# Routing in five groups instead of four, gates and loads at other places, and first scores between the two spreadings

## The chip, the cores and the metric

One core of one Trainium2 chip. The metric is the device time of one launch in microseconds (us).

## The reference

Input x is 2 sequences of 2048 tokens, 256 wide. A tanh recurrence over the normalised rows is added to x. Then comes the part that the change touches, an attention whose values are mixed from experts:

```
q = x@Wq, k = x@Wk                      (8 heads of 64)
gl_v = x@Ws                             (8 heads x 5 experts)
wv = topk_mask(gl_v, 2) * sigmoid(gl_v)
xv = x@Wv                               (5 experts of 64, shared by the heads)
v = sum_e wv[head, e] * xv[e]
attn = softmax(q k^T / 8) v
out = sum_e topk_mask(x@Wd, 2)[head, e] * attn @ Wo[e]
```

All in float32; x in the last part is a layer norm of the sum, and `out` is added to that sum.

## The kernel before, in words

Rows lie 128 tokens to a tile, 16 tiles j for each of the two sequences. Order is written out by hand: each engine runs its own program, and counters (semaphores) tie them.

**The routing stage.** TensorE goes through j = 0 to 15. For each j it turns the normalised rows (L891) and multiplies those of tile j-1 by the joint weight of values and expert logits (`token_products`, L989), one product for each sequence. ScalarE's `tokens` copies each product out of PSUM three ways: exp of the gate logits (L1195), the logits (L1197), and 320 value columns to `tok_sb`, a ring of four (L1201). SyncE stores each of them to DRAM (L421) and, behind the stores of j = 5, 7, 9, 11, 13 and 15, reads back two tiles of sequence 0 at a time (`load_values(0)` to `(5)`, L363); two more come behind the loop. A load waits for GpSimd to be done with the buffer three loads before.

The top 2 of 5 experts are found by ranks, four tiles at a time (j0 = 0, 4, 8, 12). VectorE's `compare(j0)` (L708) makes four arrays `above[d]`, one for each distance d between experts; it waits for all tokens of the four tiles and until the ranks before are counted, since `above` is one buffer. GpSimd's `count_ranks(j0)` (L482) adds and subtracts each into `rank`, eight instructions. VectorE's `sigmoids` (L712, and a reciprocal, L713) and `choose` (L719, L720, which counts up `gates_ready`) then make gates. GpSimd's `values(t, part)` multiplies loaded values by gates (L506, two instructions) and adds experts (L513, L519, L522) into `v_sb`. Its order is ranks(0), values 0 and 1, ranks(4), values 2 and 3, ranks(8), values 4 and 5, and in the main loop ranks(12) first.

Beside this, TensorE already multiplies queries by keys for the maxima of the softmax: `maximum(m)`, m = 0 to 15 for the first unit, into the one buffer `mx_ps` (L797). VectorE reduces each (L602), so product m+1 waits for reduction m. m = 0 to 8 stand beside j = 5 to 13, m = 9 and 10 both beside j = 14, m = 11 beside j = 15, the last four behind the last token products. VectorE's hand-written order between them is:

```
compare(0); m0 sigmoids(0) m1 choose(0) m2 m3 compare(4)
m4 sigmoids(4) m5 choose(4) m6 m7 compare(8)
m8 sigmoids(8) m9 choose(8) m10 ... m15, shift; compare(12)
```

**The main loop.** 32 units of 16 steps, two steps a block. A unit begins with a shift (the negative maxima): for unit 0 TensorE spreads it over partitions in two halves (`spread_shift(0, s_pair[0])`, then `s_pair[1]`, L806, 16 products in all), and ScalarE's `shift_over(0)` copies the second to `shift_t` (L1123). Each step: ScalarE seeds a score bank with the shift (L1117), TensorE adds the scores (L818), ScalarE takes the exponential (L1089), TensorE multiplies by values (L830), VectorE sums the lower half of the probabilities (L630) and GpSimd the upper half (L562). Products of steps 12 to 15 need values 6 and 7, which GpSimd mixes at steps 8 to 15 once the last gates are known. `sigmoids(12)` stands at g = 4 on VectorE and `choose(12)` at g = 8. Of the first scores, step 0 goes straight onto the first spread half and step 1 waits for `shift_over(0)`.

Of the kernel before, what the change touches and what calls it, by code (L numbers as in the profile page):

```python
# [8 lines left out]
ALU = mybir.AluOpType  # L9
# [15 lines left out]
JT = T // P  # L25
# [28 lines left out]
HALVES = (slice(0, DH), slice(DH, P))  # L54

# [89 lines left out]
def layer(nc, x, wi_t, wh_t, bi, bh, wq, wk, w_tok, wo, out):  # L147
# [5 lines left out]
    with ExitStack() as ctx:  # L153
# [191 lines left out]
        with nc.Block() as block:  # L345

            @block.sync
            def _(sp):
# [65 lines left out]
                for j in range(JT):  # L414
                    if j in (2, 4):
                        store_rows1(1 + j // 2)
                    if j == 5:
                        sp.wait_ge(back, L)
                    for t in (B * j, B * j + 1):
                        sp.wait_ge(tok_out, 3 * t + 3)  # L420
                        sp.dma_start(xv_dram[t % B, t // B], tok_sb[:, t % TOKBUF, :]).then_inc(xv_stored[t % TOKBUF], 16)  # L421
                    if j >= 5 and j % 2:
                        load_values((j - 5) // 2)
                    if j == 14:
                        sp.dma_start(wo_sb[:, 0:2, :], wo[0:2 * P].rearrange("(c p) d -> p c d", p=P)).then_inc(wo_in, 16)
                        sp.dma_start(wo_sb[DH:P, 2, :], wo[2 * P:XV]).then_inc(wo_in, 16)
# [33 lines left out]
            def _(pool):  # L460
# [14 lines left out]

                def count_ranks(j0):

                    rk = rank[:, :, j0:j0 + 4].rearrange("p c j g e -> p c (j g) e")
                    for d in range(1, E):
                        pool.wait_ge(compared, j0 + d)  # L480
                        for to, operation in ((rk[:, :, :, 0:E - d], ALU.add), (rk[:, :, :, d:E], ALU.subtract)):
                            ins = e.tensor_tensor(to, to, above[d], operation)  # L482
                            links[0] += 1
                            ins.then_inc(rank_link, 1)
                            pool.wait_ge(rank_link, links[0])
                    e.sem_inc(ranked, 1)
# [7 lines left out]
                def values(t, part):  # L494
# [4 lines left out]
                    if part == 0:  # L499
# [3 lines left out]
                        if p == 0:  # L503
                            pool.wait_ge(gates_ready, n // 2 + 1)
                        for j in range(2):
# [65 lines left out]
                e.memset(wo_sb[0:DH, 2, :], 0.0).then_inc(consts, 1)  # L571
                for t in range(6):
                    if t % 2 == 0:
                        count_ranks(2 * t)
                    for part in range(4):
                        values(t, part)
                for g in range(STEPS + BLOCK):
                    p, s = divmod(g, PAIR)
                    u, j = divmod(g, UNIT)
                    if g >= BLOCK:  # L580
                        add_high(g - BLOCK)
                    if u == 0:
                        if j == 0:
                            count_ranks(12)
                        if j >= 8:
                            values(4 + j // 4, j % 4)
                    elif u <= NU - NCH and j < 8:
                        values(((u - 1) // NCH + 1) * (JT // 2) + 2 * ((u - 1) % NCH) + j // 4, j % 4)
                    if 9 <= j <= 14 and u:
                        mix(u - 1, (j - 9) // 3, (j - 9) % 3)  # L590
# [5 lines left out]
            def _(eng):  # L596
# [35 lines left out]
                def inverse(u):  # L632
                    p, c = divmod(u, NCH)
                    b, hp = divmod(p, PAIRS)
                    eng.wait_ge(sums_turned, u + 1)
                    v.reciprocal(inv[:], columns_bank(u)[:].rearrange("p (i h n) -> p i h n", i=4, h=2)[:, :, :, 0]
                                 ).then_inc(inv_known, 1)
                    eng.wait_ge(inv_known, u + 1)
                    if u:
                        eng.wait_ge(o_mixed, 2 * u)  # L640
                    else:
                        eng.wait_ge(gates_ready, JT // 4)
                    v.tensor_tensor(chosen[:], gates[:, B + b, 4 * c:4 * c + 4, 2 * hp:2 * hp + 2, :],
                                    inv[:].unsqueeze(3).to_broadcast([P, 4, 2, E]), ALU.mult).then_inc(inv_ready, 1)
# [55 lines left out]

                def compare(j0):

                    eng.wait_ge(tok_out, 3 * B * (j0 + 4))
                    if j0:
                        eng.wait_ge(ranked, j0 // 4)
                    lg = logit[:, :, j0:j0 + 4].rearrange("p c j g e -> p c (j g) e")
                    for d in range(1, E):
                        v.tensor_tensor(above[d], lg[:, :, :, d:E], lg[:, :, :, 0:E - d], ALU.is_gt).then_inc(compared, 1)  # L708

                def sigmoids(j0):  # L710
                    w = gates[:, 0:B, j0:j0 + 4].rearrange("p c j g e -> p c (j g e)")
                    link(v.tensor_scalar(w, w, 1.0, None, ALU.add))  # L712
                    link(v.reciprocal(w, w))  # L713

                def choose(j0):

                    eng.wait_ge(ranked, j0 // 4 + 1)
                    top, to = [a[:, :, j0:j0 + 4].rearrange("p c j g e -> p c (j g e)") for a in (rank, gates)]
                    link(v.tensor_scalar(to[:, B:], top[:, B:], SEL - 0.5, None, ALU.is_lt))  # L719
# [12 lines left out]
                compare(0)  # L732
                for m in range(UNIT):
                    maximum(m)
                    if m < 12 and m % 4 == 0:
                        sigmoids(m)
                    elif m < 12 and m % 4 == 1:
                        choose(m - 1)
                    elif m in (3, 7):
                        compare(m + 1)  # L740
                compare(12)
                for g in range(0, STEPS + BLOCK, BLOCK):
# [10 lines left out]
                    for m in ahead[1:]:  # L753
                        maximum(m)
                    if g == 4:
                        sigmoids(12)
                    elif g == 8:
                        choose(12)
                inverse(NU - 1)
# [4 lines left out]
            def _(pe):  # L764
# [260 lines left out]
                pe.wait_ge(tok_out, 3 * B * JT)  # L1025
                spread_shift(0, s_pair[0])
                spread_shift(0, s_pair[1]).then_inc(shift_turned, 1)
                for g in range(0, STEPS, BLOCK):
                    ahead = maxima_in(g)
                    for m in ahead[0:1]:  # L1030
                        maximum(m)
                    for step in (g, g + 1):
                        scores(step)
# [38 lines left out]
            def _(act):  # L1072
# [147 lines left out]
                for b in range(B):  # L1220
                    tokens(B * (JT - 1) + b)
                shift_over(0)
                act.wait_ge(stored, 16 * 4 * B)
                for g in range(0, STEPS, BLOCK):
                    u, j = divmod(g, UNIT)
                    if u and j == 2:
                        outputs_over(u - 1)
                    for step in (g, g + 1):
                        exponential(step)
# [53 lines left out]
```

## Time and profile before

| what | before |
|---|---|
| median of 3 runs (lowest to highest) | 1607.07 us (1605.76 to 1608.0) |
| the profiled execution, its own time | 1606.4 us |
| its span (first to last instruction) | 1604.6 us |
| TensorE busy | 1525.5 us (95%) |
| GpSimd busy | 1314.0 us (82%) |
| ScalarE busy | 1230.7 us (77%) |
| VectorE busy | 1044.2 us (65%) |
| granted TensorE clock, mean | 0.984 |

The shares are means over stages. The recurrence ends near 117 us, the routing stage lies from about 131 to 235 us, and the main loop takes the rest. A granted clock of 1.00 is 2.4 GHz, 0.50 is 1.2 GHz.

### The profile page before, as it was taken

The numbers are of one execution on the slowest core, as the hardware profiler recorded it, in microseconds if no ns is written. First come the engines' busy times: TensorE is split into PE (matmuls) and PEld (weight loads), VectorE is DVE, ScalarE is ACT, GpSimd is POOL, SyncE is SP. The second block draws the span as 40 slices with busy tenths as digits, with TensorE's granted clock in tenths as the row PEclk, the third lists the DMA queues.
The fourth block names the chain that finished last, engine by engine and source line by source line (L and its number), as shares of the span: only waits on it lengthen the run. The fifth ranks groups of instructions, "written<-read, shape, count | busy, mean of one in ns | idle before, by whom it ended". The sixth has DMA issues, their size and how long they took to land.

```text
span 1604.6 us, 23741 instructions
## 1 busy us (share of the span) xinstructions
PE 1525.5 (95%) x7633; PEld 642.9 (40%) x7633; DVE 1044.2 (65%) x1377; ACT 1230.7 (77%) x1551; POOL 1314.0 (82%) x1200
## 2 busy tenths in 40 slices
PE   6989969999999999999999999999999999999997
PEld 5985433333333333333333333333333333333333
DVE  7106447777777777777777776676666677787632
ACT  3324627788888888888888888888888888898883
POOL 1006665989999999999999998888888889998766
PEclk9997979999999999999999999999999999999999
DMA  3005320101111111111111121110211111100112
GB/s 135 0 1 128 106 91 1 40 9 31 30 37 30 31 30 37 30 31 30 37 47 47 47 68 52 52 51 21 81 51 28 37 33 30 31 14 14 34 40 60
DMA packets 79686, 68.39 MB, mean 43 GB/s; under 512 B 34832, under 2 KB 74832, under 8 KB 79056
## 3 DMA queue, kind: packets, MB, share of 16 engines
q1 hardware_dynamic: 79568, 66.94, 14.8%
q8 instruction: 59, 0.97, 0.3%
q14 instruction: 59, 0.48, 0.1%
HBM read 50.55 MB, written 16.37 MB: 42 GB/s over the span
## 4 chain that ended last, share of the span: by engine, by line
PE 79%; ACT 10%; issue 4%; DVE 3%; POOL 3%; DMA 1%; ACTq 0%; SPq 0%; POOLq 0%; DVEq 0%
PE av L830 28%; PE s_ps L818 19%; PE mx_ps L797 9%; ACT probs L1089 9%; PE s_ps L781 7%; PE s_ps L911 3%; PE s_ps L922 3%; PE s_ps L884 2%; PE s_ps L838 2%; PE s_ps L844 2%; PE s_ps L989 2%; DVE tops L602 1%; PE s_ps L870 1%; POOL rank L482 1%; PE mx_ps L884 1%
## 5 line engine op out<-in xcount | busy, mean ns | idle before, releaser
L602 DVE TENSOR_REDUCE tops<-mx_ps 128x2 f32<-128x1024 f32 x512 | 625.1, 1221 | 334.3 <-PE mx_ps L797 331.3
L562 POOL TENSOR_TENSOR sum_hi<-sum_hi,probs 128x512 f32<-128x512 f32 x448 | 572.1, 1277 | 99.1 <-ACT probs L1089 86.4
L1089 ACT ACTIVATE probs<-s_ps 128x1024 f32<-128x1024 f32 x512 | 497.2, 1022 | 154.5 <-PE s_ps L818 94.7
L1117 ACT ACTIVATE s_ps<-shift_t 128x1024 f32<-128x1024 f32 x510 | 515.2, 1024 | 44.9 <-DVE y L651 21.0
L830 PE MATMUL av<-probs,v_sb 128*64 128x512 f32 x2048 | 492.1, 601 | 0.3 <-POOL v_sb L522 0.3
L818 PE MATMUL s_ps<-q_s,k_s 64*128 64x512 f32 x2048 | 490.6, 597 | 1.3 <-ACT s_ps L1117 1.3
L797 PE MATMUL mx_ps<-k_hi,q_hi 64*128 64x512 f32 x1024 | 294.7, 572 | 24.6 <-DVE tops L602 23.6
L630 DVE TENSOR_TENSOR sum_ps<-probs,sum_ps 128x512 f32<-128x512 f32 x416 | 287.2, 690 | 35.5 <-ACT probs L1089 16.1
L818 PEld LDWEIGHTS s_ps<-q_s,k_s 64*128 64x128 f32 x2048 | 180.6, 186 | 157.1 <-ACT s_ps L1117 111.3
L797 PEld LDWEIGHTS mx_ps<-k_hi,q_hi 64*128 64x128 f32 x1024 | 95.9, 184 | 343.8 <-DVE tops L602 233.6
L830 PEld LDWEIGHTS av<-probs,v_sb 128*64 128x64 f32 x2048 | 132.7, 136 | 250.3 <-issue 235.5
L506 POOL TENSOR_TENSOR mixed_v<-xv_c,gates 128x640 f32<-128x640 f32 x128 | 158.6, 1261 | 32.5 <-DMA xv_c<-xv_dram 20.7
L536 POOL TENSOR_TENSOR mixed_o<-o_rows,chosen 128x640 f32<-128x640 f32 x128 | 158.4, 1259 | 8.9 <-ACT o_rows L1141 4.0
L290 POOL TENSOR_TENSOR sm<-st 128x8 f32<-128x8 f32 (+1 forms) x5 | 1.0, 207 | 119.4 <-DVE st L729 118.8
L513 POOL TENSOR_TENSOR mixed_v<-mixed_v 128x512 f32<-128x512 f32 x64 | 82.1, 1283 | 0.5
L547 POOL TENSOR_TENSOR acc<-acc,mixed_o 128x640 f32<-128x640 f32 x48 | 74.3, 1547 | 0.2
L1164 ACT ACTIVATE h_t<-s_ps,bias 128x128 f32 (+1 forms) x96 | 30.1, 364 | 57.6 <-PE s_ps L922 56.6
L542 POOL TENSOR_TENSOR acc<-acc,mixed_o 128x640 f32<-128x640 f32 x48 | 74.1, 1543 | 0.2
L781 PE MATMUL s_ps<-xn_t,w_odd 128*64 128x512 f32 x256 | 62.0, 605 | 2.8
L781 PE MATMUL s_ps<-xn_t,w_even 128*64 128x512 f32 x256 | 62.0, 609 | 2.2
L519 POOL TENSOR_TENSOR v_sb<-mixed_v 128x256 f32<-128x256 f32 x64 | 51.2, 800 | 4.5 <-issue 0.4
L989 PE MATMUL s_ps<-w_tok_sb,xn_t 128*128 128x400 f32 x128 | 52.4, 536 | 0.0
(120 smaller groups left out, 1143.0 us busy)
## 6 DMA issues: line engine op xcount, KB each, us to landing
xv_c<-xv_dram SPq DMA_DIRECT2D x64, 320.0 KB, 3.1
shift_t<-shift_dram SPq DMA_DIRECT2D x29, 512.0 KB, 5.1
xv_dram<-tok_sb SPq DMA_DIRECT2D x32, 160.0 KB, 1.8
x_sb<-x SPq DMA_DIRECT2D x4, 1024.0 KB, 7.5
x_dram<-x_sb SPq DMA_DIRECT2D x8, 512.0 KB, 5.7
x<-x_dram SPq DMA_DIRECT2D x32, 128.0 KB, 2.3
out<-y SPq DMA_DIRECT2D x64, 64.0 KB, 2.1
acc_dram<-acc SPq DMA_DIRECT2D x4, 640.0 KB, 3.5
```

The source lines that it names most:

```text
L506: linked(e.tensor_tensor(mixed_v[:, j], xv_c[t % 3][:, j].unsqueeze(1).to_broadcast([P, 2, E, DH]), gates[:, p // PAIRS, 2 * n + j, p % PA ...
L536: linked(e.tensor_tensor(mixed_o[:, j], o_rows[:, 2 * batch + j].unsqueeze(2).to_broadcast([P, 2, E, DH]), chosen[:, 2 * batch + j].unsque ...
L562: e.tensor_tensor(a, a0, x, ALU.add).then_inc(hi_added, 1)
L602: v.tensor_reduce(tops[:, u % 2, i, c, :], mx_ps[:], AX.X, ALU.max).then_inc(mx_free, 1)
L630: v.tensor_tensor(to[:], x, former, ALU.add).then_inc(lo_added, 1)
L781: ins = mm(bank_of(key)[half, :], w_pair[p % 2][:, k, 0 if what == "k" else 1, half], tokens[:, k, :], start=(k == 0), stop=(k == DC - 1))
L797: ins = mm(mx_ps[:, h, :], q_hi[u % SLOTS][HALVES[h], i * P:(i + 1) * P], k_hi[p % 2][HALVES[h], c * CH:(c + 1) * CH], start=True, stop=True)
L818: mm(s_ps[2 * pair_of(g) + h], k_s[p % 2][HALVES[h], j * P:(j + 1) * P], q_s[u % SLOTS][HALVES[h], :], start=False, stop=True, skip_group_ ...
L830: ins = mm(av[HALVES[h], :], v_sb[p % 2][:, j, h, :], probs[g % PBUF][:, h, :], start=(j == 0), stop=(j == UNIT - 1))
L989: last = mm(s_ps[t % B][:, 0:XV + GL], x2_t[:, k, t % B, t // B * P:(t // B + 1) * P], w_tok_sb[:, k, :], start=(k == 0), stop=(k == DC - 1))
L1089: a(probs[g % PBUF][:], s_pair[pair_of(g)][:], ACT.Exp, scale=SCALE).then_inc(exp_done, 2)
L1117: a(s_pair[pair_of(g)][:], shift_t[u % 2][:].bitcast(F32), ACT.Copy).then_inc(seed_in, 1)
```

## The change

- Groups of tiles: (0, 4), (4, 8), (8, 12), (12, 15), (15, 16), numbered n = 0 to 4. `compare`, `sigmoids`, `choose` and `count_ranks` take n; `above` is used up to the group's size.
- GpSimd: ranks(0), values 0 and 1, ranks(1), values 2, ranks(2), values 3, ranks(3), values 4 and 5, ranks(4), all ahead of the main loop.
- VectorE: `choose(0)` behind m2, `choose(1)` behind m7; `compare(1)` and `compare(2)` just ahead of m4 and m8; ahead of m12 `compare(3)`, `sigmoids(3)` and `choose(2)`; `compare(4)` behind m15; `sigmoids(4)` at g = 2, `choose(3)` at g = 4, `choose(4)` at g = 6.
- SyncE: loads 0 and 1 behind the stores of j = 5, load 2 at j = 6, 3 at 9, 4 at 10, 5 at 14.
- TensorE: spread half 0, scores(0), spread half 1; ScalarE: exponential(0) ahead of `shift_over(0)`.

The diff, cut:

```diff
+ROUTED = [(0, 4), (4, 8), (8, 12), (12, 15), (15, 16)]
...
-                    if j >= 5 and j % 2:
-                        load_values((j - 5) // 2)
+                    for t in {5: (0, 1), 6: (2,), 9: (3,), 10: (4,), 14: (5,)}.get(j, ()):
+                        load_values(t)
...
-                            pool.wait_ge(gates_ready, n // 2 + 1)
+                            pool.wait_ge(gates_ready, next(i for i, (lo, hi) in enumerate(ROUTED) if 2 * n + 1 < hi) + 1)
...
-                for t in range(6):
-                    if t % 2 == 0:
-                        count_ranks(2 * t)
-                    for part in range(4):
-                        values(t, part)
+                for n, ts in enumerate(((0, 1), (2,), (3,), (4, 5), ())):
+                    count_ranks(n)
+                    for t in ts:
+                        for part in range(4):
+                            values(t, part)
...
-                        if j == 0:
-                            count_ranks(12)
...
-                        eng.wait_ge(gates_ready, JT // 4)
+                        eng.wait_ge(gates_ready, len(ROUTED))
...
-                    eng.wait_ge(tok_out, 3 * B * (j0 + 4))
-                    if j0:
-                        eng.wait_ge(ranked, j0 // 4)
+                    lo, hi = ROUTED[n]
+                    eng.wait_ge(tok_out, 3 * B * hi)
+                    if n:
+                        eng.wait_ge(ranked, n)
...
                 for m in range(UNIT):
+                    if m in (4, 8):
+                        compare(m // 4)
+                    elif m == 12:
+                        compare(3)
+                        sigmoids(3)
+                        choose(2)
                     maximum(m)
-                    if m < 12 and m % 4 == 0:
-                        sigmoids(m)
-                    elif m < 12 and m % 4 == 1:
-                        choose(m - 1)
-                    elif m in (3, 7):
-                        compare(m + 1)
-                compare(12)
+                    if m in (0, 4, 8):
+                        sigmoids(m // 4)
+                    elif m in (2, 7):
+                        choose(m // 4)
+                compare(4)
...
-                    if g == 4:
-                        sigmoids(12)
-                    elif g == 8:
-                        choose(12)
+                    if g == 2:
+                        sigmoids(4)
+                    elif g in (4, 6):
+                        choose(g // 2 + 1)
...
                 spread_shift(0, s_pair[0])
+                scores(0)
                 spread_shift(0, s_pair[1]).then_inc(shift_turned, 1)
...
-                    for step in (g, g + 1):
+                    for step in (g, g + 1) if g else (1,):
                         scores(step)
...
+                exponential(0)
                 shift_over(0)
...
-                    for step in (g, g + 1):
+                    for step in (g, g + 1) if g else (1,):
                         exponential(step)
```

## Rows read from the trace of the kernel before

**Rows 1.** The window view, three stretches; its columns stand in the first line.
```profile
core 0: us, PE busy (x) PEld busy (x) DVE busy (x) ACT busy (x) POOL busy (x), PEclk, DMA share, GB/s
177.00:191.00 14.00, 14.00 (x57) 6.86 (x56) 5.19 (x6) 10.13 (x35) 10.37 (x10) 1.00 0.38 119
...
212.70:222.80 10.10, 5.03 (x10) 2.00 (x12) 3.17 (x4) 0.86 (x4) 7.81 (x10) 0.50 0.00 1
...
400.00:440.00 40.00, 39.56 (x190) 14.29 (x186) 29.13 (x34) 34.92 (x40) 36.54 (x31) 1.00 0.10 30
```

**Rows 2.** The chain of waits in order of time: start us, us, what.
```profile
176.04 3.93 DMA xv_c<-xv_dram
...
193.44 0.49 DVE gates L720
```

**Rows 3.** TensorE timeline: start us, us, engine, line, work, count, [idle before it].
```profile
190.12 1.61 PE L989 MATMUL s_ps<-w_tok_sb,xn_t 128*128 128x400 f32 x4
195.12 0.50 PE L797 MATMUL mx_ps<-k_hi,q_hi 64*128 64x512 f32 x2 [3.39 <-DVE tops L602]
...
206.18 0.50 PE L797 MATMUL mx_ps<-k_hi,q_hi 64*128 64x512 f32 x2 [1.39 <-DVE tops L602]
...
217.77 0.80 PE L797 MATMUL mx_ps<-k_hi,q_hi 64*128 64x512 f32 x2 [7.76 <-DVE tops L602]
218.49 3.03 PE L989 MATMUL s_ps<-w_tok_sb,xn_t 128*128 128x400 f32 x4
...
235.07 3.65 PE L806 MATMUL s_ps<-ident_r,shift 128*128 128x128 f32 x16 [1.63 <-DVE shift L609]
...
239.24 3.61 PE L818 MATMUL s_ps<-q_s,k_s 64*128 64x512 f32 x8
```

**Rows 4.** VectorE timeline of the same stretch: compares, gates and reductions.
```profile
175.63 1.16 DVE L708 TENSOR_TENSOR above<-logit 128x512 f32<-128x512 f32 x2 [1.01 <-ACT tok_sb L1201]
...
202.60 2.15 DVE L713 RECIPROCAL gates<-gates 128x320 f32<-128x320 f32 x1
...
216.09 0.49 DVE L720 SCALAR_TENSOR_TENSOR gates<-rank,gates 128x320 f32<-128x320 f32 x1
...
227.42 1.22 DVE L602 TENSOR_REDUCE tops<-mx_ps 128x2 f32<-128x1024 f32 x1 [7.59 <-PE mx_ps L797]
...
234.84 1.78 DVE L708 TENSOR_TENSOR above<-logit 128x512 f32<-128x512 f32 x2
...
237.44 1.43 DVE L708 TENSOR_TENSOR above<-logit 128x128 f32<-128x128 f32 x1
```

**Rows 5.** GpSimd timeline: ranks counted and values mixed.
```profile
167.92 2.48 POOL L506 TENSOR_TENSOR mixed_v<-xv_c,gates 128x640 f32<-128x640 f32 x2 [1.66 <-DMA xv_c<-xv_dram]
...
185.43 4.67 POOL L482 TENSOR_TENSOR rank<-rank,above 128x512 f32<-128x512 f32 x4
...
194.10 2.47 POOL L506 TENSOR_TENSOR mixed_v<-xv_c,gates 128x640 f32<-128x640 f32 x2 [1.11 <-DVE gates L720]
...
198.80 0.72 POOL L522 TENSOR_TENSOR v_sb<-v_sb,mixed_v 128x256 f32<-128x256 f32 x1
```

**Rows 6.** The first blocks of the main loop: GpSimd, VectorE, TensorE, ScalarE timelines.
```profile
257.70 1.27 POOL L562 TENSOR_TENSOR sum_hi<-sum_hi,probs 128x512 f32<-128x512 f32 x1
...
257.90 1.26 DVE L712 TENSOR_SCALAR gates<-gates 128x320 f32<-128x320 f32 x1
...
262.65 0.50 PE L797 MATMUL mx_ps<-k_hi,q_hi 64*128 64x512 f32 x2 [2.35 <-DVE tops L602]
...
259.52 1.94 ACT L1089 ACTIVATE probs<-s_ps 128x1024 f32<-128x1024 f32 x2 [0.40 <-issue]
...
268.07 1.94 ACT L1089 ACTIVATE probs<-s_ps 128x1024 f32<-128x1024 f32 x2 [4.61 <-issue]
```

**Rows 7.** GpSimd timeline: first value work of the main loop.
```profile
271.55 2.47 POOL L506 TENSOR_TENSOR mixed_v<-xv_c,gates 128x640 f32<-128x640 f32 x2 [9.67 <-DVE gates L720]
```

**Rows 8.** One line's instructions, ns min/median/max: VectorE's first add of each unit.
```profile
L630 DVE TENSOR_TENSOR sum_ps<-probs x32: 687/690/2981, 248.6 to 1538.5; 128x512 f32<-128x512 f32 x32
```

More of the change, by code:

```diff
@@ L474, in norm_link, with count_ranks @@
                     pool.wait_ge(norm2_link, norm_links[0])
-                def count_ranks(j0):
-                    rk = rank[:, :, j0:j0 + 4].rearrange("p c j g e -> p c (j g) e")
+                def count_ranks(n):
+                    lo, hi = ROUTED[n]
+                    rk = rank[:, :, lo:hi].rearrange("p c j g e -> p c (j g) e")
                     for d in range(1, E):
-                        pool.wait_ge(compared, j0 + d)
+                        pool.wait_ge(compared, (E - 1) * n + d)
                         for to, operation in ((rk[:, :, :, 0:E - d], ALU.add), (rk[:, :, :, d:E], ALU.subtract)):
-                            ins = e.tensor_tensor(to, to, above[d], operation)
+                            ins = e.tensor_tensor(to, to, above[d][:, :, 0:(hi - lo) * H], operation)
                             links[0] += 1
@@ L699, in _, with compare, sigmoids, choose @@
                     eng.wait_ge(h_ready, 2 * (WARM + C * L))
-                def compare(j0):
-                    eng.wait_ge(tok_out, 3 * B * (j0 + 4))
-                    if j0:
-                        eng.wait_ge(ranked, j0 // 4)
-                    lg = logit[:, :, j0:j0 + 4].rearrange("p c j g e -> p c (j g) e")
+                def compare(n):
+                    lo, hi = ROUTED[n]
+                    eng.wait_ge(tok_out, 3 * B * hi)
+                    if n:
+                        eng.wait_ge(ranked, n)
+                    lg = logit[:, :, lo:hi].rearrange("p c j g e -> p c (j g) e")
                     for d in range(1, E):
-                        v.tensor_tensor(above[d], lg[:, :, :, d:E], lg[:, :, :, 0:E - d], ALU.is_gt).then_inc(compared, 1)
-                def sigmoids(j0):
-                    w = gates[:, 0:B, j0:j0 + 4].rearrange("p c j g e -> p c (j g e)")
+                        v.tensor_tensor(above[d][:, :, 0:(hi - lo) * H], lg[:, :, :, d:E], lg[:, :, :, 0:E - d], ALU.is_gt
+                                        ).then_inc(compared, 1)
+                def sigmoids(n):
+                    w = gates[:, 0:B, slice(*ROUTED[n])].rearrange("p c j g e -> p c (j g e)")
                     link(v.tensor_scalar(w, w, 1.0, None, ALU.add))
                     link(v.reciprocal(w, w))
-                def choose(j0):
-                    eng.wait_ge(ranked, j0 // 4 + 1)
-                    top, to = [a[:, :, j0:j0 + 4].rearrange("p c j g e -> p c (j g e)") for a in (rank, gates)]
+                def choose(n):
+                    eng.wait_ge(ranked, n + 1)
+                    top, to = [a[:, :, slice(*ROUTED[n])].rearrange("p c j g e -> p c (j g e)") for a in (rank, gates)]
                     link(v.tensor_scalar(to[:, B:], top[:, B:], SEL - 0.5, None, ALU.is_lt))
```

## The prediction

> **What bounds the kernel now.** I read the page first: TensorE is busy for 95% of the span, and only slices 4 to 7 of 40 show dips. The window view says where: from 177 to 191 us TensorE works all the time at full clock, from 212.7 to 222.8 us it works 5.03 of 10.1 us at half clock; from 400 us on it works 39.56 of 40 us [rows 1]. So whatever the change gives must come from between about 157 and 300 us, and it reaches the end only because the full main loop behind simply starts earlier.
>
> The chain of waits names the cause. Load 1 comes at 176.04 us behind a store that waits for tokens, takes 3.93 us, then GpSimd mixes values, counts ranks, and the gates come at 193.44 us [rows 2]. VectorE stands in front of these gates in `choose`, with reduction m6 queued behind, and since `mx_ps` is one buffer TensorE stands too. The TensorE timeline shows it three times: idle 3.39, 1.39 and 7.76 us ahead of m7, m10 and m11 [rows 3]; behind the first and the last the token product takes about 3.03 us instead of 1.61 us. Reduction m12 is at 227.42 us [rows 4], and everything until the first scores at 239.24 us follows from it. A second, smaller place is at g = 4: VectorE's 1.26 us and the 2.15 us reciprocal hold a reduction, TensorE idles 2.35 us, and the exponentials come 8.55 us after those before (259.52 to 268.07), where the blocks behind keep 4.35 us [rows 6].
>
> **What two-input instructions of VectorE cost beside GpSimd.** This decides the size. The four compares of a group take 1.7 us in all when GpSimd is idle (from 175.63). The same four at 234.84 us, beside GpSimd's work, take 4.0 us; the last one takes 1.43 us instead of 0.39 [rows 4]. The instruction at 257.90 us ends at 259.16 us, 0.2 us behind the GpSimd add that ended at 258.97 us [rows 6]: it waited for its end. The Trainium skill ("SBUF — State Buffer", section "SBUF: two separate sides") has the rule: the port pair shared by VectorE and GpSimd is an exclusive lock held for a whole instruction, for VectorE's instructions with two SBUF inputs or in a two-port mode. By that rule, the trace agrees; a chip that shared the pair would give the first rival below. Reductions from PSUM and the reciprocal show no such wait: all take 1.22 and 2.15 us [rows 4]. Before, GpSimd happened to be idle at two of the compares after the first, as it waited for a load. The change takes those loads away, so it puts compares beside busy GpSimd.
>
> **The change part by part.** One mixing of values goes from 194.10 to 199.5 us, 5.4 us; ranks of four tiles go from 185.43 us to just ahead of the gates at 193.44, 7.6 us [rows 5, 2]. Each is unchanged; the three-tile and one-tile groups cost 5.7 and, as fixed costs weigh more, about 3 us, so GpSimd has some 1 us more to do.
>
> (a) Load 1 early: values(0) starts at 168.0 us as before [rows 5], values(1) follows at 173.4 with no wait for a DMA. compare(1) starts at 175.63 as before and now waits behind four value instructions (0.3, 1.3, 0.7, 0.7 us): it ends at 180.5 instead of 177.4, m4 at 181.7, and product m5, earlier at 180.4, waits 1.4 us. Sigmoids(1) stay ahead of m5, which just meets TensorE. All to product 22 shifts by 1.4 us, from 191.7 (190.12 + 1.61 [rows 3]) to 193.1.
>
> (b) choose(1) is behind m7 and ranks(1) end at 188.3, so m7 doesn't wait: 193.1 instead of 195.12, and product 23 ends at full clock at 195.1, 3.4 us earlier. Queued behind the later gates is values(2), which starts at 195.75, GpSimd having idled 7 us; its xv load is long there.
>
> (c) compare(2) starts at 195.9, at the same moment as values(2). Four waits of 1.1, 1.25, 1.25 and 0.7 us on top of 1.7: it ends at 202.0, m8 at 203.2, where before m8 ended at 202.3. Sigmoids(2) lose one more wait of 0.9 us to a rank instruction: m9 ends at 207.7, product m10 is at 207.8 (before 206.18). TensorE has idled 2.6 and 4.0 us here, so I expect half clock for part of what follows.
>
> (d) Now the large stall, 7.76 us ahead of m11, is gone, as no `choose` stands between m9 and m12. From product m10 to the end of product 29 there are 5.8 us at full clock, about 10 at half; I take 8.2, hence 216.0 against 221.5 before [rows 3]. ScalarE's copies: compare(3) starts at 216.7. ranks(2), from 202.8, are ready at 210.7.
>
> (e) Ahead of m12 now stand compare(3), sigmoids(3) and choose(2): three quarters of 1.7 us, three quarters of 0.33 + 2.15, and 0.33 + 0.49 [rows 4], 4.0 us. GpSimd counts ranks(3) as soon as the first compare is done, so three compares and three gate instructions each meet a rank instruction of 0.6 to 1.2 us (the largest four take 4.67) [rows 5]: 4.0 us more. Reduction m12 starts at 224.7 instead of 227.42: **2.7 us gained**. TensorE's third key projection and last two products end near 221 and hide in it; without the locks they would be the bound. m12 to the shift takes 7.5 us as before. Bounds of (a) to (e): every wait nil gives m12 at 212.4, 15 us gained; each VectorE instruction passed by two GpSimd instructions gives about 228, 0.5 us lost.
>
> (f) First scores between spreadings. Before: 3.65 us of spreading, m16, 3.61 us of scores [rows 3]. After: the half spread 1.8, scores(0) 1.8, half spread 1.8, then step 1 must wait for ScalarE's copy of about 1.0 us, over m16's 0.7. Exponential 0 comes 2.5 us earlier, but nothing waits for it alone, since the seed of step 2 waits for exponential 1. **0.4 us lost** (from 0.5 gained to 0.7 lost).
>
> (g) Sigmoids(4) are a quarter, 0.65 us plus at most 1.3 of lock, in VectorE's idle time at g = 2. At g = 4 choose(3) costs 0.65 us plus up to 1.1 of lock, where 3.4 stood. Of 8.55 - 4.35 = 4.2 us come back 2.6 to 4.2: **3.4 us gained**, with the half clock behind it.
>
> (h) GpSimd waited 9.67 us for the last gates [rows 7] and then had a backlog. Gates 4 are now there at g = 4, so values 6 can start at g = 8, near 261 us. What hung on it was one first add of 2.98 us instead of 0.69 [rows 8] at a unit's start and a short wait for values: 0 to 1.4 us, I take **0.8 us gained**. ranks(4), three us, end near 240 against 245, hidden behind the first exponentials.
>
> (i) SyncE: the same six loads. Load 4 waits for values(1) (180.2) at j = 10, where the queue comes some 5 us ahead of product 22; load 5 for values(2) (201.2 plus locks) at j = 14, near 216. Both cover; a late one would stop the stores, the ring of four and ScalarE. Nothing.
>
> Sum: 2.7 - 0.4 + 3.4 + 0.8 = 6.5 us off the profiled execution's 1606.4. The median of the runs is 1607.07, 0.7 above; I set the forecast against it: **1600.6 us**. Within it the range is 1597 to 1604.
>
> **Rivals.** *No lock to speak of* (17 in 100). If GpSimd and VectorE alternate at no cost, TensorE's own work is the bound: m12 at 212.4, 15 us, plus 4.2 and 1.4 less 0.4, some 20 us: 1587. For it: 32 first adds with two SBUF inputs have a median of 690 ns [rows 8] beside a GpSimd that is mostly busy. Against it: 1.26 and 1.43 us above. Partial luck lies between.
>
> *The block ahead of m12 swallows the stage* (14 in 100). If GpSimd's back-to-back instructions pass VectorE twice, the 8.0 us of (e) become 10.7 and m12 stays at 227.4; with the lower 2.6 of (g) and the 0.4 lost, less a lock at g = 2, that is 1 to 2 us: 1605.5, within 0.2%. For it: an add of 2.98 us can only have lost twice.
>
> *Slower: first adds collide in the main loop* (7 in 100). GpSimd is 10 us further on at the first units. The first add of each unit is the one with two SBUF inputs: median 690 ns, maximum 2981 [rows 8], so mostly free now. Where it meets value work it costs up to 2.3 us in front of a reduction. Three such units eat the gain, five make it slower by over 0.2%; nine give 1607.1 - 6.5 + 20.7 = 1621. Against it: both engines are paced by the exponentials, so the phase should return.
>
> What remains, the forecast, has 62 in 100. 0.2% is 3.2 us, about what a measurement can tell from no change. Faster by more: 62 + 17 = 79; same 14; slower 7. Range for 8 in 10: 1588, into the first rival, to 1605.5, into the second.
>
> **What would show it.** Right: TensorE's idle time ahead of m11 under 2 us; compares of groups 1 to 3 taking about 4.9, 6 and 4 us instead of 1.7; GpSimd idle some 7 us ahead of values(2); reduction m12 near 225; exponentials of g = 4 to 6 under 6 us apart. Wrong: compares at 1.7 us beside busy GpSimd; m12 before 216 or after 228; first adds over 1.2 us in many units; a TensorE wait for values.

## The result, and the profile after

The changed kernel takes 1601.22 us (median of 6 runs, 1598.66 to 1603.5), the kernel before 1606.45 us (6 runs). The ratio is 0.9966 (0.9955 to 0.9978): faster by 5.2 us between the medians, 0.34% by the ratio. The forecast was 6.5 us, to 1600.6 us. The profiled execution has a span of 1599.7 us, 4.9 less than before.

The window view, as in [rows 1]:

```profile
core 0: us, PE busy (x) PEld busy (x) DVE busy (x) ACT busy (x) POOL busy (x), PEclk, DMA share, GB/s
177.00:191.00 14.00, 12.98 (x52) 6.13 (x52) 9.07 (x8) 9.20 (x32) 9.89 (x11) 1.00 0.37 118
205.50:212.20 6.70, 5.85 (x13) 3.33 (x14) 2.02 (x2) 1.32 (x5) 6.04 (x8) 0.50 0.07 26
222.50:242.90 20.40, 14.55 (x42) 6.82 (x42) 9.98 (x11) 4.10 (x4) 14.85 (x20) 0.50 0.15 45
400.00:440.00 40.00, 39.55 (x188) 14.30 (x186) 29.35 (x35) 34.95 (x39) 36.40 (x32) 1.00 0.12 30
```

Between 177 and 191 us TensorE is no longer full (12.98 of 14 us). There is a stretch at half clock of 6.7 us from 205.5 us, and a second one of 20.4 us from 222.5 us, in which the spreading of the shift and the first scores lie; before, the last stretch of half clock at this place lasted from 229.7 to 243.3 us. The main loop is as full as before.

TensorE's timeline, as in [rows 3]:

```profile
202.08 0.51 PE L805 MATMUL mx_ps<-k_hi,q_hi 64*128 64x512 f32 x2 [1.93 <-DVE tops L604]
206.35 0.80 PE L805 MATMUL mx_ps<-k_hi,q_hi 64*128 64x512 f32 x2 [3.76 <-DVE tops L604]
207.07 3.03 PE L997 MATMUL s_ps<-w_tok_sb,xn_t 128*128 128x400 f32 x4
...
212.92 0.50 PE L805 MATMUL mx_ps<-k_hi,q_hi 64*128 64x512 f32 x2
...
223.69 0.80 PE L805 MATMUL mx_ps<-k_hi,q_hi 64*128 64x512 f32 x2 [3.54 <-DVE tops L604]
...
230.35 1.94 PE L814 MATMUL s_ps<-ident_r,shift 128*128 128x128 f32 x8 [1.64 <-DVE shift L611]
232.22 2.08 PE L826 MATMUL s_ps<-q_s,k_s 64*128 64x512 f32 x4
234.22 1.97 PE L814 MATMUL s_ps<-ident_r,shift 128*128 128x128 f32 x8
...
237.31 2.08 PE L826 MATMUL s_ps<-q_s,k_s 64*128 64x512 f32 x4 [0.39 <-ACT shift_t L1132]
...
239.74 3.51 PE L789 MATMUL s_ps<-xn_t,w_odd 128*64 128x512 f32 x8
```

The 7.76 us ahead of product m11 are gone: it starts at 212.92 us without a wait. But TensorE now idles 1.93 and 3.76 us ahead of m9 and m10, and 3.54 us ahead of m13, where before it idled none, 1.39 and 1.32 us. Each half of the spreading takes 1.94 us at half clock, each score 2.08 us, and the key projection of 239.74 us 3.51 us, where it took 1.97 us before.

VectorE, as in [rows 4]:

```profile
175.46 2.89 DVE L711 TENSOR_TENSOR above<-logit 128x512 f32<-128x512 f32 x2 [1.00 <-ACT tok_sb L1210]
...
195.35 3.26 DVE L711 TENSOR_TENSOR above<-logit 128x512 f32<-128x512 f32 x2 [0.25 <-ACT tok_sb L1210]
198.53 1.52 DVE L711 TENSOR_TENSOR wh_sb<-logit 128x256 f32<-128x256 f32 x1
...
205.07 1.22 DVE L604 TENSOR_REDUCE tops<-mx_ps 128x2 f32<-128x1024 f32 x1
...
215.69 0.93 DVE L711 TENSOR_TENSOR above<-logit 128x384 f32<-128x384 f32 x2 [1.01 <-ACT tok_sb L1210]
...
218.65 0.90 DVE L716 TENSOR_SCALAR gates<-gates 128x240 f32<-128x240 f32 x1
...
221.27 0.56 DVE L723 TENSOR_SCALAR gates<-rank 128x320 f32<-128x320 f32 x1
...
222.42 1.21 DVE L604 TENSOR_REDUCE tops<-mx_ps 128x2 f32<-128x1024 f32 x1
```

The compare at 175.46 us took 2.89 us for its first two instructions where it took 1.16 before. All four instructions of a compare take 4.64 us there, 5.54 us from 195.35 and 3.03 us (a group of three tiles) from 215.69. Reduction m12 comes at 222.42 us instead of 227.42. GpSimd, as in [rows 5]:

```profile
195.27 2.92 POOL L510 TENSOR_TENSOR mixed_v<-xv_c,gates 128x640 f32<-128x640 f32 x2 [7.67 <-DVE gates L724]
...
216.33 3.92 POOL L486 TENSOR_TENSOR rank<-rank,above 128x384 f32<-128x384 f32 x4 [1.69 <-DVE above L711]
```

It idles 7.67 us for the gates behind m7 and then starts values(2) 0.08 us ahead of the compare. In the main loop, VectorE's gates of groups 4 (sigmoids), 3 and 4:

```profile
251.35 0.65 DVE L717 RECIPROCAL gates<-gates 128x80 f32<-128x80 f32 x1
...
256.02 1.15 DVE L723 TENSOR_SCALAR gates<-rank 128x240 f32<-128x240 f32 x1
...
261.19 1.30 DVE L723 TENSOR_SCALAR gates<-rank 128x80 f32<-128x80 f32 x1
262.53 1.23 DVE L724 SCALAR_TENSOR_TENSOR gates<-rank,gates 128x80 f32<-128x80 f32 x1
```

and ScalarE's exponentials, as in [rows 6]:

```profile
257.63 1.94 ACT L1098 ACTIVATE probs<-s_ps 128x1024 f32<-128x1024 f32 x2 [0.46 <-issue]
...
262.82 1.94 ACT L1098 ACTIVATE probs<-s_ps 128x1024 f32<-128x1024 f32 x2 [1.24 <-issue]
...
268.97 1.94 ACT L1098 ACTIVATE probs<-s_ps 128x1024 f32<-128x1024 f32 x2 [2.20 <-issue]
```

These are the exponentials of steps 6, 8 and 10. They are 5.19 and 6.15 us apart, where 8.55 and 4.3 stood (VectorE's gate work at g = 4 and 6 holds the products ahead of steps 8 and 10). The first is shorter because the sigmoids of the last group are small and stand elsewhere (0.65 us for the reciprocal instead of 2.15); the longer second is new, as both gate instructions of `choose(4)`, 80 elements each, wait for GpSimd (1.30 and 1.23 us). The first adds, as in [rows 8]:

```profile
L632 DVE TENSOR_TENSOR sum_ps<-probs x32: 690/692/1742, 246.7 to 1533.2; 128x512 f32<-128x512 f32 x32
```

The longest is 1742 ns instead of 2981. None stands in front of the products at the start of unit 1 any more.

**Where the time went.** The span divides into four parts that need no model: from its start to compare(0); from there to reduction m12, called the stage below; from there to the exponential of step 2, the second part; and the rest. Before, they are 156.8, 70.6, 21.0 and 1356.1 us; after, 156.7, 65.7, 24.1 and 1353.2. So the stage gave 4.9 us, the first scores took 3.1 back, and the main loop gave 2.9.

### The profile page after: what moved, and what is told of

Read it like the earlier page. It is cut to its first block, busy times and chain, and to the rows that moved or that the text cites. A ratio compares the mean times of both kernels' runs of the same rounds, so it can differ in the third digit from the quotient of the medians.

```text
span 1599.7 us, 23763 instructions
## 1 busy us (share of the span) xinstructions
PE 1525.1 (95%) x7633; PEld 642.2 (40%) x7633; DVE 1054.3 (66%) x1385; ACT 1230.7 (77%) x1551; POOL 1316.6 (82%) x1208
## 4 chain that ended last, share of the span: by engine, by line
PE 82%; ACT 10%; DVE 4%; issue 3%; POOL 1%; DMA 0%; ACTq 0%; DVEq 0%; POOLq 0%
PE av L838 28%; PE s_ps L826 19%; PE mx_ps L805 9%; ACT probs L1098 9%; PE s_ps L789 8%; PE s_ps L919 3%; PE s_ps L930 3%; PE s_ps L997 2%; PE s_ps L892 2%; PE s_ps L846 2%; PE s_ps L852 2%; DVE tops L604 1%; PE s_ps L878 1%; PE mx_ps L892 1%; DVE sum_ps L632 1%
## 5 line engine op out<-in xcount | busy, mean ns | idle before, releaser
L805 PE MATMUL mx_ps<-k_hi,q_hi 64*128 64x512 f32 x1024 | 293.4, 569 | 19.3 <-DVE tops L604 17.1
L510 POOL TENSOR_TENSOR mixed_v<-xv_c,gates 128x640 f32<-128x640 f32 x128 | 158.9, 1263 | 10.6 <-DVE gates L724 7.7
L919 PE MATMUL s_ps<-xn_t,wi_sb 128*128 (+1 forms) x384 | 50.7, 275 | 1.7 <-DVE xn_t L670 0.9
```

The costliest lines, as they stand in the source:

```text
L510: linked(e.tensor_tensor(mixed_v[:, j], xv_c[t % 3][:, j].unsqueeze(1).to_broadcast([P, 2, E, DH]), gates[:, p // PAIRS, 2 * n + j, p % PA ...
L805: ins = mm(mx_ps[:, h, :], q_hi[u % SLOTS][HALVES[h], i * P:(i + 1) * P], k_hi[p % 2][HALVES[h], c * CH:(c + 1) * CH], start=True, stop=True)
L919: last = nc.tensor.matmul(z[q % 2][m][:, 0:P], wi_sb[:, k, m * P:(m + 1) * P], xn_t[:, k, s, :], start=(k == 0), stop=alone and k == DC - 1)
```

## The experiments

The last three columns are read from the profiled executions, the ratio is to the kernel before on the same chip. The start varies between executions (156.0 to 158.9 us, whatever the kernel), so the parts are the better measure of an edit; they come from one execution each.

| run | median us | ratio (95%) | compare(0) to m12 | m12 to exponential 2 | rest |
|---|---|---|---|---|---|
| before | 1606.45 | 1 | 70.6 | 21.0 | 1356.1 |
| changed | 1601.22 | 0.9966 (0.9955 to 0.9978) | 65.7 | 24.1 | 1353.2 |
| e1 scores back | 1597.14 | 0.9936 (0.9919 to 0.9952) | 65.4 | 20.4 | 1351.6 |
| e2 before, scores alone | 1608.14 | 1.0003 (0.9993 to 1.0012) | 70.5 | 23.3 | 1355.1 |
| e3 values wait | 1598.45 | 0.9947 (0.9931 to 0.9964) | 61.8 | 24.3 | 1351.8 |
| e4 gates back | 1595.56 | 0.9931 (0.9915 to 0.9948) | 62.1 | 22.3 | 1352.7 |
| e5 TensorE busy | 1595.74 | 0.9933 (0.9917 to 0.9950) | 65.6 | 19.4 | 1351.2 |
| e6 loads back | 1599.25 | 0.9954 (0.9937 to 0.9970) | 63.5 | 23.2 | 1352.6 |
| e7 four groups | 1599.71 | 0.9960 (0.9946 to 0.9974) | 63.5 | 22.9 | 1355.1 |
| e8 = e1 + e5 | 1594.27 | 0.9924 (0.9907 to 0.9940) | 65.5 | 18.4 | 1352.6 |
| e9 before, ranks alone | 1602.05 | 0.9972 (0.9961 to 0.9982) | 63.9 | 20.5 | 1356.3 |
| e10 before, loads alone | 1597.08 | 0.9942 (0.9925 to 0.9959) | 61.2 | 20.3 | 1356.4 |
| e11 = e4 + e8 | 1593.06 | 0.9912 (0.9896 to 0.9929) | 61.9 | 19.5 | 1352.7 |
| e12 = e11 + two edits | 1592.11 | 0.9909 (0.9893 to 0.9926) | 59.7 | 20.5 | 1351.6 |

**The order of the first scores (e1, e2).** e1 takes it out of the changed kernel:

```diff
                 spread_shift(0, s_pair[0])
-                scores(0)
                 spread_shift(0, s_pair[1]).then_inc(shift_turned, 1)
...
-                    for step in (g, g + 1) if g else (1,):
+                    for step in (g, g + 1):
                         scores(step)
...
-                exponential(0)
                 shift_over(0)
...
```

> The changed kernel with the first scores behind both spreadings again. The gain was 4.8 us at reduction m12 and 1.8 us at the exponential of step 2, so 3.1 us were lost between. Theory A, the order itself costs 1.3 us (step 1 waits for a copy that waits for the second spreading) and the rest is the half clock: 1600.0 us, the exponential of step 2 about 1 us earlier. Rival B, all of it is the half clock, whose end at 242.9 us doesn't move with the work: within 0.3 us of the changed kernel. Rival C, the order helps as the change's words suggest: slower by 1 us or more.

e2 puts the same lines alone into the kernel before.

> The kernel before with only the new order of the first scores. Theory A: slower than before by 0.4 to 1.3 us, exponential 1 that much later, nothing else moved. Rival B: no change within 0.3 us. Rival C: faster by 1 us or more, since the exponential of step 0 comes 2.5 us earlier.

e1 took 3.7 us off the second part (and 1.6 off the rest, 1.2 of it at `choose(4)`, where the exponentials are 4.99 instead of 6.15 us apart), from 24.1 to 20.4; e2 added 2.3 to it, from 21.0 to 23.3. Rivals B and C fall by e1: it is faster than the changed kernel, and half clock ends earlier. In these two profiles the new order is a loss of two to three times the 1.3 us that theory A gave it. But e2's runs as a whole show no change outside the interval, so in the kernel before a loss of the whole time is not shown. The windows of e1 show why it is more than what the order costs by itself:

```profile
224.10:237.60 13.50, 8.14 (x28) 5.51 (x30) 8.68 (x10) 1.02 (x1) 12.32 (x16) 0.50 0.19 61
237.80:250.00 12.20, 10.61 (x52) 3.62 (x50) 7.50 (x8) 10.16 (x12) 4.83 (x7) 1.00 0.01 3
```

Half clock ends at 237.8 us, 13.7 us after it began, instead of lasting 20.4 us, and what follows runs at full clock. TensorE in e1:

```profile
236.02 2.70 PE L826 MATMUL s_ps<-q_s,k_s 64*128 64x512 f32 x8
...
239.10 1.94 PE L789 MATMUL s_ps<-xn_t,w_odd 128*64 128x512 f32 x8
```

Both scores stand one behind the other and run into the full clock (2.70 us for eight products), and the key projection takes 1.94 instead of 3.51 us. In the changed kernel and in e2 TensorE idles 0.39 us for the copy of the shift ahead of the second score. TensorE in e2:

```profile
243.79 2.08 PE L818 MATMUL s_ps<-q_s,k_s 64*128 64x512 f32 x4 [0.39 <-ACT shift_t L1124]
```

Half clock lasts 3.4 us longer than before in e2's profile (17.1 against 13.7 us), 6.8 us longer in the changed kernel. It is no simple consequence of that idle time: e4 and e7, both below, have it too and their half clock lasts 13.7 us. What sets the length stays open. At this place it was 10.2 us in e9 and e10, 13.7 before and in e1, e4 and e7, some 17 in e2 and e6, 20.4 in the changed kernel and 23.8 in e3; so taking the order out shortens it, but so does moving the gates or going back to four groups, with the order left in.

**TensorE kept busy (e5, e8).** Twelve added products (24 matrix instructions in the profile) go into the bank of `av`, which nobody reads there:

```diff
+                def keep_busy(n):
+                    for _ in range(n):
+                        mm(av[:], k_s[0][HALVES[0], 0:P], q_s[0][HALVES[0], :], start=True, stop=True)
...
                 for m in range(12, UNIT):
                     maximum(m)
+                    keep_busy(6 if m == 12 else 2)
```

> The changed kernel with twelve more products of TensorE into a bank that nobody reads, in its idle time behind the products m12 (six), m13, m14 and m15 (two each). Theory, the half clock from 222.5 to 242.9 us follows from TensorE's idle time behind product m12: the clock stays at 1.00 or comes back early, spreading and first scores take 2.2 and 1.9 us instead of 3.9 and 4.2, the exponential of step 2 is 3 to 5 us earlier, 1596.5 to 1598.5 us. Rival, the clock isn't tied to what TensorE does there: still half, and the added products at half clock make it 1 to 3 us slower.

> Both at once: first scores behind both spreadings, and the twelve added products. Alone they took 4.1 and 5.5 us off the changed kernel. Theory, both save the same half clock from 222 to 243 us, and at full clock the order costs only about 0.5 to 1 us: 1594.5 to 1595.5 us, the exponential of step 2 at most 1 us earlier than with the added products alone. Rival, two separate savings: 1591.6 us.

```profile
222.50:242.90 20.40, 18.40 (x75) 8.36 (x73) 12.46 (x15) 6.94 (x8) 15.03 (x20) 1.00 0.17 48
```

In the same stretch, from 222.5 to 242.9 us, the clock is 1.00 all through. Half a spreading takes 1.11 us, a score 1.13, the projection 1.94:

```profile
231.22 1.11 PE L814 MATMUL s_ps<-ident_r,shift 128*128 128x128 f32 x8
...
235.53 1.13 PE L826 MATMUL s_ps<-q_s,k_s 64*128 64x512 f32 x4 [0.68 <-ACT shift_t L1137]
...
236.82 1.94 PE L789 MATMUL s_ps<-xn_t,w_odd 128*64 128x512 f32 x8
```

The second part falls by 4.7 us, from 24.1 to 19.4. The run did 0.8 us better than the lower end of the theory's range. The mean granted clock says the same of the other executions: 0.990 or 0.991 in all four of e5, 0.984 or 0.985 in all six of the changed kernel. So that stretch of half clock does follow from TensorE's idle time behind products m12 to m15; how much of the filling was needed, and at which of them, was not tried. With both edits (e8) the second part falls by another 1.0 us only, to 18.4: the two save the same half clock, and at full clock the order of the scores costs 1.0 us. The rival of e8 (1591.6 us) falls.

**GpSimd held back from the compares (e3).**

```diff
                     for t in ts:
+                        if t in (1, 2):
+                            pool.wait_ge(compared, (E - 1) * (t + 1))
```

> The changed kernel, but GpSimd begins values(1) only when compare(1) is done, and values(2) when compare(2) is done; nothing left out. Theory, each two-input instruction of VectorE waits for the end of a GpSimd instruction: both compares fall from 4.5 and 5.5 us to 1.7, product m5 no longer waits, reduction m9 is near 201.5 instead of 205.1, TensorE's idle time ahead of m10 shrinks little (the sigmoids stay), reduction m12 comes 1.5 to 3 us earlier, 1598.5 to 1600 us. Rival, the compares are slow for another reason (tokens late, memory writes): they keep 4.5 and 5.5 us and the time is the same or, with GpSimd later, up to 2 us longer.

VectorE's timeline of e3, the first two instructions of compares 1, 2 and 3:

```profile
175.43 1.16 DVE L713 TENSOR_TENSOR above<-logit 128x512 f32<-128x512 f32 x2 [1.00 <-ACT tok_sb L1212]
...
194.23 1.16 DVE L713 TENSOR_TENSOR above<-logit 128x512 f32<-128x512 f32 x2 [0.25 <-ACT tok_sb L1212]
...
209.28 1.99 DVE L713 TENSOR_TENSOR above<-logit 128x384 f32<-128x384 f32 x2 [1.03 <-ACT tok_sb L1212]
```

With GpSimd idle they take 1.16 us, as in [rows 4]; compare(3), which nobody protected, now meets values(3) and takes 1.99 us for its first two instructions, on three tiles. In all, compares 1 and 2 take 1.82 and 1.81 us instead of 4.64 and 5.54, and m12 comes 3.9 us earlier although GpSimd starts values(1) and (2) later. That is the lock, measured by its absence: 6.5 us of waiting in two compares. It is a term that the forecast had priced at 3.1 + 4.3 = 7.4 us. What comes behind m12 didn't get shorter with it: TensorE now idles 6.03 us ahead of m13, half clock lasts 23.8 us, and the second part takes 24.3 us.

```profile
219.74 0.79 PE L807 MATMUL mx_ps<-k_hi,q_hi 64*128 64x512 f32 x2 [6.03 <-DVE tops L606]
```

**The later gates undone (e4).**

```diff
                         sigmoids(3)
-                        choose(2)
                     maximum(m)
                     if m in (0, 4, 8):
                         sigmoids(m // 4)
-                    elif m in (2, 7):
+                    elif m in (1, 5, 9):
                         choose(m // 4)
```

> The changed kernel with its gates at the old places: choose(0), (1) and (2) behind m1, m5 and m9. Theory, with the load early the old places no longer cost much, and the later gates only leave GpSimd idle for 7.7 us and push values(2) onto compare(2): choose(1) finds its ranks at 187.6 us, one microsecond after m5; values(2) is over before compare(2) starts, which takes 1.7 to 2.5 us instead of 5.5; ranks(2) end near 205 and choose(2) holds m10 by at most 3 us; reduction m12 comes 2 to 6 us earlier, 1595.5 to 1599.5 us. Rival, the later gates are what removed the stall ahead of m11: TensorE idles 5 us or more there again and the time is 1603 to 1606 us.

The rival falls: the later gates weren't needed to remove the stall ahead of m11, and they cost 3.6 us of the stage. GpSimd in e4:

```profile
188.22 2.47 POOL L510 TENSOR_TENSOR mixed_v<-xv_c,gates 128x640 f32<-128x640 f32 x2 [1.11 <-DVE gates L724]
...
195.63 5.05 POOL L486 TENSOR_TENSOR rank<-rank,above 128x512 f32<-128x512 f32 x4 [1.98 <-DVE above L711]
```

values(2) starts at 188.22 us instead of 195.27 and is over before the compare, which takes 3.91 us instead of 5.54 (two of its instructions still meet ranks). TensorE idles 3.91 us ahead of m10, as much as with the later gates (3.76), since there the reciprocal of the sigmoids and the slower compare held it. And the block ahead of m12 is shorter by `choose(2)`.

**The other parts one by one (e6, e7).** e6 puts the loads back to j = 5, 7, 9, 11, 13, 15; e7 has four groups again, with only `choose(2)` ahead of m12, `compare(3)` behind m15, `sigmoids(3)` at g = 4 and `choose(3)` at g = 8:

```diff
-ROUTED = [(0, 4), (4, 8), (8, 12), (12, 15), (15, 16)]
+ROUTED = [(0, 4), (4, 8), (8, 12), (12, 16)]
```

> The changed kernel with the loads of values at the old places (j = 5, 7, 9, 11, 13, 15). Theory of the lock: load 1 lands at 180 us again, so GpSimd is idle at compare(1), which takes 1.8 us instead of 4.6; ranks(1) end near 193, just ahead of choose(1) at 194, so nothing waits more than 1 us; later loads are in time but load 3 (by some us); reduction m12 within 1.5 us of the changed kernel, 1600 to 1602.5 us. Rival, the early loads carry the gain: m7 to m12 slip by 4 us or more, 1604 us or more.

> The changed kernel with four groups of four tiles again: ahead of m12 stands choose(2) alone, compare(3) behind m15, its sigmoids at g = 4 and its gates at g = 8. Theory: reduction m12 comes 2 to 2.5 us earlier, as TensorE's last products are then the bound, but the block of four compares, the sigmoids at g = 4 (3.3 us) and the late values 6 and 7 (up to 1.7 us) come back: 1602 to 1605 us. Rival, the split gives nothing: 1599 to 1601.5 us.

VectorE in e6, compare(1):

```profile
176.79 1.16 DVE L711 TENSOR_TENSOR above<-logit 128x512 f32<-128x512 f32 x2 [1.00 <-ACT tok_sb L1210]
```

Both did better than theory. e6: with the early loads gone, compare(1) meets an idle GpSimd and takes 1.83 us; the stage is 2.2 us shorter. So by the profiles, among the later gates the early loads cost time. Compare(2) still takes 5.5 us there, as the later gates alone put values(2) on it. e7: the stage is 2.2 us shorter, the rest 2.0 us longer (the exponentials of steps 6 and 8 are 7.2 us apart instead of 5.2, and the late values come back). The second part is 0.9 us shorter in e6 and 1.2 in e7, with shorter half clock. Theory had the gain at m12 of e7 right, but took the loss behind it too large and left the second part out, so the time is the rival's, 1599 to 1601.5 us. By the runs neither e6 nor e7 can be told from the changed kernel, as the intervals overlap.

**The parts alone in the kernel before (e9, e10).**

```diff
-                for t in range(6):
-                    if t % 2 == 0:
-                        count_ranks(2 * t)
+                for j0, ts in ((0, (0, 1)), (4, (2,)), (8, (3, 4, 5))):
+                    count_ranks(j0)
+                    for t in ts:
```

> The kernel before with only GpSimd's order changed: ranks of the second group, values 2, ranks of the third group, values 3, 4, 5. Gates, loads, groups and first scores as before. Theory, the order of GpSimd alone takes away the stall ahead of m11: ranks of the third group end near 208 instead of 215.3, choose behind m9 at 208 instead of 215.7, reduction m12 at 219.5 to 221 instead of 227.4; the main loop gives nothing, 1599 to 1601 us. Rival, the parts need each other (loads too late without the early ones): 1603 us or more.

> The kernel before with only the loads at the new places. Theory: values(1) follows values(0) at once, compare of the second group takes 4 to 5 us beside it, its ranks end near 187.6 instead of 193.0, the stall of 3.39 us ahead of m7 goes; everything of GpSimd up to the third ranks is 5 to 8 us earlier and the stall ahead of m11 shrinks by as much: reduction m12 at 220 to 223, 1600 to 1603 us. Rival, loads are hidden anyway: 1605.5 us or more.

Each alone takes away the stall ahead of m11 and more of the stage than the whole change: 6.7 us (e9) and 9.4 us (e10), against 4.9. They give nothing in the rest, where the whole change gave 2.9, so by the whole time e9 is no faster than it and e10's interval still overlaps its own. VectorE in e10, the two gates and m12:

```profile
187.66 0.33 DVE L719 TENSOR_SCALAR gates<-rank 128x320 f32<-128x320 f32 x1 [2.77 <-POOLq L486]
...
208.03 0.33 DVE L719 TENSOR_SCALAR gates<-rank 128x320 f32<-128x320 f32 x1 [2.75 <-POOLq L486]
...
217.94 1.23 DVE L602 TENSOR_REDUCE tops<-mx_ps 128x2 f32<-128x1024 f32 x1 [5.50 <-PE mx_ps L797]
```

The gates come at 187.66 and 208.03 us, where they came at 193.08 and 215.73; VectorE waits 2.77 and 2.75 us for them, and m12 is at 217.94 us. The whole of e10 is a change of two lines in SyncE's program, and its ratio is 0.9942; it did better than its theory, at m12 by 2 us and more. e9's m12, at 222.52 us with a start 1.8 us later than before, is where theory put it; its compare(8) meets the end of values(2) and then its own ranks and takes 4.33 us, and its median is 1 us above the expected range.

**The best version (e11, e12).** e11 joins e4, e1 and e5. e12 adds two edits, six more unused products ahead of m10 and a wait of GpSimd ahead of the fourth ranks:

```diff
+                                if m == 10:
+                                    keep_busy(6, sum_ps)
                                 maximum(m)
...
+                    if n == 3:
+                        pool.wait_ge(compared, (E - 1) * (n + 1))
                     count_ranks(n)
```

> The changed kernel with three edits of the runs before together: gates at the old places (5.7 us off alone), first scores behind both spreadings, and the twelve added products (6.9 us off together). Theory, the first acts ahead of reduction m12 and the others behind it, so they add up to most of the sum: 1589.5 to 1591.5 us. Rival, the clock's gain is one and the same: 1594 us.

> The kernel of three edits, and besides GpSimd waits with the fourth ranks until all four compares of that group are done, and six more added products stand between the products m9 and m10. Theory: that compare takes 1.4 us instead of 3.0, the stretch of half clock that began near 202 us goes, reduction m12 is another 2 to 3.5 us earlier: 1587 to 1589 us. Rival: TensorE's last token products or the ranks bound m12 anyway, within 1 us of the kernel of three edits.

e12, VectorE ahead of m12:

```profile
213.71 0.93 DVE L713 TENSOR_TENSOR above<-logit 128x384 f32<-128x384 f32 x2 [1.00 <-ACT tok_sb L1217]
...
215.39 1.65 DVE L719 RECIPROCAL gates<-gates 128x240 f32<-128x240 f32 x1
218.27 1.23 DVE L606 TENSOR_REDUCE tops<-mx_ps 128x2 f32<-128x1024 f32 x1 [1.22 <-PE mx_ps L806]
```

The compare's first two instructions take 0.93 us, all four 1.45 instead of 3.03, and no stretch of half clock is left from 139 us to the last 2 us of the span. The stage is down to 59.7 us, yet the second part rose by 1.0 us, because the six products behind m12 now hold product m13 (its reduction comes 5.3 us after that of m12, 2.1 in the changed kernel). In e11 that reduction comes 4.3 us after m12's, and the second part is 19.5 us against 18.4 in e8. Both medians missed their theories, by 1.6 and 3.1 us, and e12 is within 1 us of e11, as its rival said, though not for the rival's reason: m12 did move. The start was late in these two profiles, 158.9 and 158.6 us against 156.5 in e8's, but e11's profile (1594.8 us) is the slowest of its four executions, so the start doesn't explain its median. e12 with 1592.11 us has the lowest median, 0.9909 (0.9893 to 0.9926) of the kernel before; by the runs it can't be told from e11, nor clearly from e8.

## Why the prediction was right in sum, and what in it was not

- **(a) Early load 1.** Compare(1) 4.64 us (forecast 4.9), idle time ahead of m5 1.02 us (1.4). It held. But the forecast gave the loads taken away as the reason for every slow compare, and that is true of compare(1) alone (e6). And the loads were weighed only within the whole: of the three parts that were run alone (e2, e9, e10) the early loads are the best, and beside the later gates they cost 2.2 us of the stage (e6).
- **(b) choose(1) behind m7.** Product m7 at 192.57 us (193.1), GpSimd idle 7.67 us (7). The times held, the judgment did not: I took this wait as free, and e4 shows that it puts values(2) on the compare. Product m7 would have gained as much with the gates behind m5 (192.09 us in e4).
- **(c) compare(2).** 5.54 us (6.1), m9 ended at 206.3 us (207.7); idle 1.93 and 3.76 us (2.6 and 4.0), half clock behind.
- **(d) The stall ahead of m11.** It went, as forecast, but the reason given (no `choose` between m9 and m12) is refuted as the needed one: with `choose` behind m9 the stall is gone too, in e4, e9 and e10, because the ranks are there sooner; 3.8 to 3.9 us ahead of m10 remain. Token product 29 ended at 214.96 us (216.0).
- **(e) The block ahead of m12, the mis-sized term.** 4.0 us of locks were forecast on top of 4.0 us of work, from 216.7 to 224.7. It ran from 215.69 to 222.42 us, 6.7 us. GpSimd had nothing to do until 216.33 us, when the second compare was already under way, so two compares met it and not three, and `choose` lost 0.2 and 0.1 us on its instructions, not 0.6 each. Gained at m12: 4.9 us instead of 2.7.
- **(f) First scores, the step that failed most.** 0.4 us lost were forecast, 3.1 us came. Its mechanism (step 1 waits for a copy, exponential 0 helps nobody) is right and costs 1.0 us at full clock (e8 against e5). What was left out is the clock: I carried half clock over as it was, with its end.
- **(g) The gates at g = 2 and 4.** 3.4 us forecast; between the exponentials of steps 6 and 8 (the forecast calls them those of g = 4 to 6) the gain is 3.36 (8.55 to 5.19). The half clock that TensorE had there before, 3.4 us from 263.9 us, is gone with it. But `choose(4)` at g = 6 had no price in the sum and cost 1.8 us of it in this profile (6.15 instead of 4.3); in e1, e3, e5 and e12 one of its two instructions met no GpSimd work (0.19 us), and in e1 the gap is 4.99 us.
- **(h) GpSimd's head start.** 0.8 us forecast, about 1.7 measured: the exponentials at the start of unit 1 are 3.73 and then 5.13 us earlier than before, where the last of unit 0 were 3.40 us earlier. VectorE's first add there took 2.98 us before (at 293.99 us) and 0.69 us after, as the forecast supposed; no run takes this term by itself.
- **(i)** In the changed kernel no load waited for a buffer of GpSimd before 225 us, so none stopped the stores, as forecast.

The errors of (a) to (e) with +2.2, (f) with -2.7, (g) with -1.9 and (h) with +0.9 cancel to -1.5: the sum is near the result because of that, which is luck. Of the rivals, *no lock* is excluded by e3. *The block swallows the stage* didn't happen. *First adds collide* did not either: their longest is 1742 ns, their median 692.

## What to carry to other kernels

When a change has several parts, price each also by itself in the old kernel: here each of four parts, undone alone, made the kernel faster (the order of the first scores, the gates) or left it as it was (the loads, the groups). The early loads and the later gates each pushed GpSimd's work onto one of VectorE's compares. Ask of an idle stretch of one engine what it protects: GpSimd waiting for a load was what made the compares cheap, and a wait of GpSimd for the compare (e3) keeps that without the late load. And a stretch at half clock can take back part of a gain in front of it: the second part grew from 21.0 to 24.1 us, and a few unused products of TensorE in its waits brought it to 19.4, a little more than the old order of the scores did (20.4).

## What the runs showed of the hardware

VectorE's instructions with two SBUF inputs took 1.16 us for a pair of 512 elements each beside an idle GpSimd and 1.6 to 3.3 us beside a busy one. The Trainium skill ("SBUF — State Buffer", section "SBUF: two separate sides") calls the pair of ports an exclusive lock held for the whole instruction; e3 agrees, with 1.82 and 1.81 us for compares that took 4.64 and 5.54. `TENSOR_SCALAR` instructions of the gates, with one such input, waited too: one of 240 elements took 0.90 us beside ranks and 0.28 us without (changed kernel and e12), one of 80 elements 1.30 us instead of 0.19 (changed kernel and e1). The latter ended at 262.49 us, GpSimd's multiplication beside it at 262.44; ports shared at half rate would have made it some 0.4 us (an estimate from the 0.19). VectorE's reductions out of PSUM took 1.21 to 1.23 us beside an idle and a busy GpSimd. TensorE's clock is 1.00 from 222.5 to 242.9 us with twelve added products (e5) and 0.50 without; stretches of half clock at this place lasted 10.2 us (e9, e10), 13.7 (before, e1, e4, e7), some 17 (e2, e6), 20.4 (changed kernel) and 23.8 (e3).
